# Graph network kernel: in the last merge turns ScalarE and GpSimd each build one of four picks, and GpSimd copies half of the rows

## The chip, the cores and the metric

The kernel runs on one core of one Trainium2 chip. The metric is the device time of one execution in microseconds (us), given as the median of the runs.

## The reference

There are 100,000 nodes with 32 features each and 50,000 edges, sorted by the node they end in (`dst`). Two layers are computed, each on a layer-normed and rectified copy `h` of the features:

```python
h = jnp.maximum(_layernorm(x), 0.0)
# layer 0: an edge network, then the maximum over the edges that end in a node
e = jnp.concatenate([h[src], h[dst], edge_attr], axis=-1)      # 96 features an edge
v = jax.nn.relu(e @ W1 + b1) @ W2 + b2                         # 96 -> 64 -> 32
x = x + jnp.maximum(jax.ops.segment_max(v, dst, num_segments=n), h)
h = jnp.maximum(_layernorm(x), 0.0)
# layer 1: the mean of the source rows over the edges that end in a node
x = x + jax.ops.segment_sum(h[src], dst, n) / jnp.maximum(deg, 1.0)[:, None]
```

## The kernel before

The edges lie in `J` = 49 groups of 1,024, each of 8 chunks of 128 edges (`C` = 392 chunks). The nodes lie in `NT` = 196 tiles of 512 (four nodes on each of 128 partitions), and all tiles of a float32 accumulator, `nodes`, stay on the chip.

The phases follow one another: tables from the sorted list; the first norm over all nodes; the edge network; and a third phase, which is the one that the change touches. In the third phase `edge_values` works out one value row for each edge of a group. It splits the row into three bfloat16 parts (`parts`, 96 columns for a chunk of edges), and the value of layer 1 is then summed into the node tiles.

That sum is a **merge** of the list of chunks and the list of tiles. A step takes one chunk and one tile. A table, `steps`, holds one word for each turn of 8 steps, with the chunk numbers packed in it. There are `M` = 74 turns, each with two halves (`f`) of four steps (`q`); the last turn has one half only. A half turn does the following:

- VectorE makes four **picks**: `pick[:, f, q, :]` is a 128 x 512 bfloat16 matrix that is 1 where the node number of a column equals the number (`rel`) that the edge of that partition wants. It is one `is_equal` for each step.
- ScalarE copies the parts of the four chunks into `step_rows[:, f, q, :]` (128 x 96) in `bring_rows`.
- TensorE multiplies, 48 small matrix products a half turn (4 steps x 4 node rows x 3 parts), into PSUM bank `f`.
- VectorE adds the bank, 128 columns a step, to the tile in `nodes`. Each add waits for the one before it.

The two halves alternate between two banks and two sets of buffers. TensorE starts half `f` of turn `t` when the bank's adds of turn `t - 1` are done (`added`), the rows are there (`rows_ready[f]`) and the picks are there (`pick2_ready[f]`). ScalarE starts its copies for a half when TensorE has finished with the buffers (`sum_ready[f]`).

During the first 48 turns the merge runs beside `edge_values`, with a turn for each group. GpSimd fetches rows with indirect transfers all this time and has nothing to do after its last one. From turn 48 (`J - 1`) on nothing but the merge is left. There VectorE's program is written out step by step (lines 950 to 966). It adds step `n` of turn `t` (`add_at`, line 888), works out the next address (lines 874, 961), makes pick `n` of turn `t + 1` (`pick_at`, line 879), and so on. ScalarE and TensorE run loops over the turns. SyncE stores finished tiles to HBM two groups a turn, behind the counter `added` (line 480).

Engines run their own programs in order, and a wait holds up everything behind it on that engine.

Of the kernel before, what the change touches and what calls it, by code (L numbers as in the profile page):

```python
# [7 lines left out]
BF16 = mybir.dt.bfloat16  # L8
I32 = mybir.dt.int32
ALU = mybir.AluOpType  # L10
ACT = mybir.ActivationFunctionType
# [6 lines left out]
NB = 8  # L18
# [4 lines left out]
HALF = 4  # L23
# [10 lines left out]
def gnn_kernel(nc, x, src, dst, edge_attr, W1, b1, W2, b2, out):  # L34
# [7 lines left out]
    N, D = x.shape  # L42
    E = src.shape[0]
    IN, HID = W1.shape
    J = -(-E // GE)
# [7 lines left out]
    M = -(-(C + NT - 1) // NB)  # L53
# [6 lines left out]
    EW = NB * D  # L60
# [18 lines left out]
    with ExitStack() as ctx:  # L79
# [3 lines left out]
        def sem(name):  # L83
            return ctx.enter_context(nc.semaphore(name))

        def sems(name, n=SLOTS):
            return [sem(f"{name}{u}") for u in range(n)]
# [4 lines left out]
        node_of = sb("node_of", [P, TILE], F16)  # L92
        rel = sb("rel", [P, STEPS])
# [3 lines left out]
        pick = sb("pick", [P, 2, HALF, TILE], BF16)  # L97
# [104 lines left out]
        assert YEARLY <= YLOW <= YKEPT < J  # L202


        pk = [scr[:, u * 3 * EW:(u + 1) * 3 * EW].rearrange("p (k w d) -> p k w d", w=3, d=D) for u in range(SLOTS)]
        best, cen2, sq2, val, rest = (scr[:, 6 * EW + k * EW:6 * EW + (k + 1) * EW].rearrange("p (k d) -> p k d", d=D)
                                      for k in range(5))
# [55 lines left out]
            "hi_ready", "rest_ready", "mid_ready", "parts_ready"))  # L263
        pick2_ready, sum_ready, added = sems("pick2_ready"), sems("sum_ready"), sem("added")
        rows_ready, out_stored = sems("rows_ready"), sem("out_stored")
        pool_held, sp_held = sem("pool_held"), sem("sp_held")

        block = ctx.enter_context(nc.Block())

        def cols(v, at, n):  # L270
            return v[:, at:at + n] if isinstance(at, int) else v[:, bass.ds(at, n)]
# [39 lines left out]
        def chunk_of(word, n):  # L311
            first = word & ((1 << FIELD) - 1)
            return (first + more_of(word, n) if n else first).with_bounds(min_val=0, max_val=C - 1)

        def tile_of(word, i, n, top=NT - 1):
            return (i * NB + n - chunk_of(word, n)).with_bounds(min_val=0, max_val=top)

        def pairs(eng, turn, turns=TURNS):
            turn(0, SLOTS)
# [170 lines left out]
        @block.gpsimd  # L490
        def _(pool):
            pool.iota(chunk_i, pattern=[[1, NB]], base=0, channel_multiplier=NB).then_inc(iotas_ready, 1)
            pool.iota(step_i, pattern=[[P, SB]], base=P - 1, channel_multiplier=-1).then_inc(iotas_ready, 1)
            pool.iota(j8_i, pattern=[[0, 1]], base=0, channel_multiplier=NB).then_inc(iotas_ready, 1)
            pool.iota(p_i, pattern=[[0, 1]], base=0, channel_multiplier=1).then_inc(iotas_ready, 1)
            pool.wait_ge(ident_zero, 2)
            pool.affine_select(out=ident, in_=ident, compare_op=ALU.not_equal, fill=1.0,
                               base=0, pattern=[[-1, P]], channel_multiplier=1).then_inc(ident_ready, 1)
            pool.affine_select(out=flip, in_=flip, compare_op=ALU.not_equal, fill=1.0,
                               base=1 - P, pattern=[[1, P]], channel_multiplier=1).then_inc(ident_ready, 1)  # L500
            pool.iota(tile_i, pattern=[[1, NT]], base=0, channel_multiplier=0).then_inc(iotas_ready, 1)
            pool.iota(node_i.rearrange("p (h n) -> p h n", h=H4), pattern=[[1, H4], [H4, P]], base=0,
                      channel_multiplier=0).then_inc(iotas_ready, 1)

            def gather(rows, table, index, j, landed):
                for k in range(NB):
                    c = j * NB + k
                    pool.indirect_dma_start(  # L508
                        rows(k), None, table,
                        bass.IndirectOffsetOnAxis(ap=index[:, c:c + 1], axis=0)).then_inc(landed, 16)  # L510

            def rows_of_dst(j):
                u, i = j % SLOTS, j // SLOTS
                if j > 1:
                    pool.wait_ge(gathered[u], 16 * NB * i)
                gather(lambda k: x_dst[:, j * NB + k, :], x, idx_dst, j, gathered[u])

            def rows_of_src(j):
                u, i = j % SLOTS, j // SLOTS
                if j > 1:  # L520
                    pool.wait_ge(gathered1[u], 16 * NB * i)
                gather(lambda k: xs_flat[:, j * AW + k * (D + 1):j * AW + (k + 1) * (D + 1)], x_aug, idx, j,
                       gathered1[u])

            pool.wait_ge(first_idx, 16)
            rows_of_dst(0)
            pool.wait_ge(idx_in, 32)
            for j in range(1, DFIRST):
                rows_of_dst(j)

            pool.wait_ge(src_in, 32)
            for u in range(SLOTS):
                pool.wait_ge(aug_out[u], 16 * (TURNS - u + (u == (J - 1) % SLOTS)))
            pool.wait_ge(y_low, 16 * YLOW)
            pool.sem_inc(pool_held, 1)
            for j in range(J):
                rows_of_src(j)
                if j + DFIRST < J:
                    rows_of_dst(j + DFIRST)

            for u in range(SLOTS):
                pool.wait_ge(cand_out[u], 16 * (TURNS - u))
            for u in range(SLOTS):
                pool.wait_ge(g_in[u], 16 * (TURNS - u))
            pool.wait_ge(low_out, 16)
            for j in range(J):
                r, i = j % RING, j // RING
                if j >= RING:
                    pool.wait_ge(best_ready, j - RING + 1)
                gather(lambda k: rows2[r][:, k, :], cand_dram, idx, j, gathered2[r])  # L550

        @block.vector
        def _(dve):
# [323 lines left out]
            def pick_at(t, n):  # L877
                f, q = n // HALF, n % HALF
                ins = dve.tensor_scalar(pick[:, f, q, :], node_of[:, :], rel[:, t * NB + n:t * NB + n + 1], None, ALU.is_equal)  # L879
                if q == HALF - 1:  # L880
                    ins.then_inc(pick2_ready[f], 1)

            def add_at(t, n, v):
# [70 lines left out]
            for t in range(J - 1, M):  # L954
                for n in range(NB if t < M - 1 else HALF):
                    add_at(t, n, place)
                    if t == M - 1 and n == HALF - 1:
                        break
                    tn, nn = (t, n + 1) if n < NB - 1 else (t + 1, 0)
                    word = step_word(dve, tn) if nn == 0 else word  # L960
                    dve.compute_val(chunk_of(word, nn))  # L961
                    if t + 1 < M - 1 or t + 1 < M and n < HALF:
                        pick_at(t + 1, n)
                    place = place_of(tn, nn, word)

        @block.scalar
        def _(act):
# [114 lines left out]
            def bring_rows(i, fresh=False, halves=2):  # L1082
                word = step_word(act, i)
                if fresh:
                    act.wait_ge(parts_ready, i + 1)
                for f in range(halves):
                    used(act, sum_ready[f], i)
                    for q in range(HALF):
                        ins = act.activation(step_rows[:, f, q, :], cols(parts, chunk_of(word, f * HALF + q) * (3 * D), 3 * D),  # L1089
                                             ACT.Copy)  # L1090
                    ins.then_inc(rows_ready[f], 1)
# [14 lines left out]
                third_phase(j)  # L1106
            two_parts(J - 1)
            bring_rows(J - 1, True)
            with act.Fori(J, M - 1) as i:
                bring_rows(i)  # L1110
            bring_rows(M - 1, halves=1)

        @block.tensor
        def _(pe):
# [73 lines left out]
                second_phase(j)  # L1188


            def sum_turn(i, halves=2):
                for f in range(halves):
                    if not (isinstance(i, int) and i == 0):
                        pe.wait_ge(added, (i - 1) * NB + (f + 1) * HALF)
                    pe.wait_ge(rows_ready[f], i + 1)
                    pe.wait_ge(pick2_ready[f], i + 1)
                    for q in range(HALF):
                        for h in range(H4):
                            for w in range(3):
                                ins = pe.matmul(sum_ps[f][:, (q * H4 + h) * D:(q * H4 + h + 1) * D],  # L1200
                                                pick[:, f, q, h * P:(h + 1) * P], step_rows[:, f, q, w * D:(w + 1) * D],
                                                start=w == 0, stop=w == 2)
                    ins.then_inc(sum_ready[f], 1)

            sum_turn(0)
            with pe.Fori(1, M - 1) as i:
                sum_turn(i)
            sum_turn(M - 1, halves=1)


_INS = ['x', 'src', 'dst', 'edge_attr_32', 'L0_gnn_W1', 'L0_gnn_b1', 'L0_gnn_W2', 'L0_gnn_b2']
# [17 lines left out]
```

## Time and profile before

| | |
|---|---|
| median of 3 runs | 1689.64 us (1687.15 to 1691.38) |
| the profiled execution's own time | 1692.03 us |
| its span, first to last instruction | 1690.2 us |
| VectorE busy | 1263.8 us, 75% |
| GpSimd busy | 1159.7 us, 69% |
| TensorE matmuls busy | 719.9 us, 43% |
| ScalarE busy | 413.3 us, 24% |
| mean granted TensorE clock | 0.643 of full speed |

The shares are averages over phases with different limits. For most of the span the chain of work that ended last runs through GpSimd's indirect transfers; the last tenth or so, in which GpSimd does nothing, has to be read by itself. Times in the rows further down are counted from the start of the span. "Busy" of one instruction runs from its start to its end, and neighbours on one engine overlap a little, so the distance from start to start is often shorter than the duration.

### The profile page before, as it was taken

How to read it: one execution, taken by the hardware profiler on the slowest of the kernel's cores; microseconds unless marked ns; L12 is line 12 of the kernel's file. 1: busy time of each engine (PE TensorE's matmuls, PEld its weight loads, DVE VectorE, ACT ScalarE, POOL GpSimd, SP SyncE). 2: the span in 40 equal slices, each digit the busy share in tenths (PEclk: the TensorE clock that was granted, in tenths of full speed). 3: DMA queues.
4: the chain of work that ended last, by engine and by line, in shares of the span. 5: the costliest groups of instructions: out<-in, count | busy, mean ns of one | idle time of the engine just before them, and what ended most of it. 6: DMA issues, size and time to landing. Idle time of an engine off the chain costs nothing.

```text
span 1690.2 us, 34923 instructions
## 1 busy us (share of the span) xinstructions
PE 719.9 (43%) x8542; PEld 503.1 (30%) x8558; DVE 1263.8 (75%) x3604; ACT 413.3 (24%) x1228; POOL 1159.7 (69%) x1188
## 2 busy tenths in 40 slices
PE   4678874000043336665655554122223222222565
PEld 2323331000032224444444333122222222222565
DVE  8589998889943337776777775587778877877898
ACT  0000002553211112221222221233333333433443
POOL 7777777777777777777777773777777777776000
PEclk9999998555565557766777776555555555555555
DMA  4264002884233336666666665522222222221244
GB/s 53 60 177 109 13 14 58 212 210 105 53 67 71 67 63 113 116 114 113 115 117 110 116 117 103 128 50 50 51 51 57 53 48 54 51 51 39 63 121 122
DMA packets 471801, 146.02 MB, mean 86 GB/s; under 512 B 312665, under 2 KB 471483, under 8 KB 471728
## 3 DMA queue, kind: packets, MB, share of 16 engines
q1 hardware_dynamic: 399818, 111.69, 28.4%
q0 software_dynamic: 37632, 19.54, 9.1%
q10 hardware_dynamic: 34278, 14.16, 3.0%
q14 instruction: 69, 0.57, 0.1%
q8 instruction: 4, 0.07, 0.0%
HBM read 82.74 MB, written 62.53 MB: 86 GB/s over the span
## 4 chain that ended last, share of the span: by engine, by line
POOL 67%; issue 24%; DVEq 3%; DVE 3%; DMA 1%; PE 1%; ACT 0%; POOLq 0%; SPq 0%; ACTq 0%
POOL xs L508 23%; POOL edges L508 23%; POOL nodes L508 22%; DVEq L961 1%; DVEq L874 1%; DVE nodes L888 1%; DMA edges<-in_dst 1%; DVE pick L879 1%; PE bank L1179 1%; DVEq L303 0%; DVE nodes L870 0%; DMA nodes<-x_and_last_edge,idx 0%; PE bank L1183 0%; DMA xs<-running_max,idx 0%; DVEq L870 0%
## 5 line engine op out<-in xcount | busy, mean ns | idle before, releaser
L508 POOL DMA_INDIRECT xs<-running_max,idx x392 | 386.7, 986 | 143.0 <-issue 119.2
L508 POOL DMA_INDIRECT edges<-in_x,edges x392 | 391.3, 998 | 126.4 <-issue 123.8
L508 POOL DMA_INDIRECT nodes<-x_and_last_edge,idx x392 | 379.9, 969 | 124.5 <-issue 124.5
L1200 PE MATMUL bank<-step_rows,pick 128*128 128x32 bf16 x7056 | 211.7, 188 | 429.6 <-DVE pick L693 358.6
L1179 PE MATMUL bank<-nodes,scr 128*128 128x256 f32 x588 | 245.2, 601 | 320.2 <-DVE nodes L797 320.2
L1200 PEld LDWEIGHTS bank<-step_rows,pick 128*128 128x128 bf16 x7056 | 200.3, 104 | 441.3 <-ACT step_rows L1089 246.4
L1179 PEld LDWEIGHTS bank<-nodes,scr 128*128 128x128 f32 x588 | 178.1, 312 | 384.4 <-issue 190.3
L693 DVE TENSOR_SCALAR pick<-node_of,edges 128x512 bf16<-128x512 f16 x592 | 177.9, 367 | 16.5 <-PE bank L1151 10.4
L1151 PE MATMUL bank<-pick,edges 128*128 128x512 bf16 x576 | 151.0, 386 | 46.8 <-DVE pick L693 46.3
L1089 ACT ACTIVATE step_rows<-edges 128x96 bf16 x588 | 148.1, 283 | 71.5 <-PE bank L1200 60.8
L693 DVE TENSOR_SCALAR pick<-node_of,rel 128x512 bf16<-128x512 f16 x392 | 144.0, 369 | 1.3 <-issue 1.3
L870 DVE TENSOR_TENSOR nodes<-nodes,bank 128x128 f32 x384 | 109.8, 286 | 33.4 <-issue 18.8
L775 DVE TENSOR_REDUCE st<-nodes 128x8 f32 (+1 forms) x49 | 20.5, 419 | 149.4 <-DMA nodes<-x_and_last_edge,idx 149.4
L1183 PE MATMUL bank<-nodes,scr 128*128 128x256 f32 x196 | 67.3, 475 | 133.7 <-ACT nodes L1057 132.9
L1151 PEld LDWEIGHTS bank<-pick,edges 128*128 (+1 forms) x592 | 56.2, 98 | 140.0 <-issue 96.1
L1183 PEld LDWEIGHTS bank<-nodes,scr 128*128 128x128 f32 x196 | 38.8, 220 | 165.0 <-ACT nodes L1057 159.4
L1049 ACT ACTIVATE nodes<-nodes 128x8 int32 (+1 forms) x49 | 10.5, 215 | 310.3 <-DMA nodes<-x_and_last_edge,idx 310.3
L915 DVE TENSOR_TENSOR scr<-xs,scr 128x256 f32<-128x256 f32 x49 | 20.8, 425 | 75.0 <-DMA xs<-running_max,idx 48.8
L879 DVE TENSOR_SCALAR pick<-node_of,rel 128x512 bf16<-128x512 f16 x196 | 69.2, 353 | 5.5 <-issue 2.9
L993 ACT ACT_TABLE_LOAD x1 | 1.3, 1283 | 281.5 <-DVE edges L736 281.5
L1078 ACT ACTIVATE edges<-scr 128x256 f32 (+1 forms) x49 | 20.4, 417 | 176.4 <-DVE scr L935 176.4
L888 DVE TENSOR_TENSOR nodes<-nodes,bank 128x128 f32 x204 | 57.7, 283 | 2.2 <-DVE nodes L888 1.0
(146 smaller groups left out, 1123.3 us busy)
## 6 DMA issues: line engine op xcount, KB each, us to landing
x_h_gain_of_edge<-nodes SPq DMA_DIRECT2D x147, 128.0 KB, 2.9
scr<-x_h_gain_of_edge SPq DMA_DIRECT2D x49, 384.0 KB
x_and_last_edge<-scr ACTq DMA_DIRECT2D x48, 264.0 KB, 3.0
nodes<-segment_masks SPq DMA_DIRECT2D x98, 128.0 KB
nodes<-in_x SPq DMA_DIRECT2D x48, 256.0 KB
out<-nodes SPq DMA_DIRECT2D x48, 256.0 KB
x_plus_h<-nodes SPq DMA_DIRECT2D x39, 256.0 KB, 2.7
nodes<-x_plus_h SPq DMA_DIRECT2D x39, 256.0 KB, 5.9
```

The source lines that it names most:

```text
L508: pool.indirect_dma_start(rows(k), None, table, bass.IndirectOffsetOnAxis(ap=index[:, c:c + 1], axis=0)).then_inc(landed, 16)
L693: ins = dve.tensor_scalar(pick[:, f, q, :], node_of[:, :], cols(table, i * NB + (f * HALF + q), 1), None, ALU.is_equal)
L775: dve.tensor_reduce(both[:, 0], XS, AX_X, ALU.add)
L870: dve.tensor_tensor(v, v, sum_ps[f][:, q * TW:(q + 1) * TW], ALU.add).then_inc(added, 1)
L879: ins = dve.tensor_scalar(pick[:, f, q, :], node_of[:, :], rel[:, t * NB + n:t * NB + n + 1], None, ALU.is_equal)
L888: dve.tensor_tensor(v, v, sum_ps[f][:, q * TW:(q + 1) * TW], ALU.add).then_inc(added, 1)
L915: dve.tensor_tensor(best, rows2[r], pk[u][:, :, 1], ALU.max).then_inc(best_ready, 1)
L1089: ins = act.activation(step_rows[:, f, q, :], cols(parts, chunk_of(word, f * HALF + q) * (3 * D), 3 * D), ACT.Copy)
L1151: ins = pe.matmul(t_ps[b][:, :], cols(mark, i * NB + (n - b * P), P), pick[:, f, q, :], start=begin and n == 0, stop=end and n == NB - 1)
L1179: ins = pe.matmul(hid_ps[:, w * EW:(w + 1) * EW], w1_sb[:, o, w, :], v, start=o == 0, stop=o == 2)
L1183: ins = pe.matmul(msg_ps, w2_sb[:, w, :], hid[:, w * EW:(w + 1) * EW], start=w == 0, stop=w == 1)
L1200: ins = pe.matmul(sum_ps[f][:, (q * H4 + h) * D:(q * H4 + h + 1) * D], pick[:, f, q, h * P:(h + 1) * P], step_rows[:, f, q, w * D:(w + 1) ...
```

## The change

It concerns turns 49 to 73 (`J` to `M - 1`), which have 49 half turns.

- VectorE makes only picks `q` = 0 and 1 of each half and signals after `q` = 1.
- ScalarE makes pick `q` = 2 in two activations: `Abs(rel - node)` into a scratch tile `apart[f]`, then `Relu(1 - apart)` into the pick. Of the four row copies it keeps `q` = 0 and 1.
- GpSimd copies rows `q` = 2 and 3, and makes pick `q` = 3 with the same `is_equal` that VectorE uses.
- ScalarE and GpSimd programs for these turns are written out and no longer loops over turns. TensorE waits for `act_share[f]` and `pool_share[f]` in place of `rows_ready[f]`.

```diff
+        apart = [scr[:, 6 * EW + f * EW:6 * EW + (f + 1) * EW].bitcast(BF16) for f in range(2)]
...
+        def late_halves():
+            return [(t, f) for t in range(J, M) for f in range(2 if t < M - 1 else 1)]
+
+        def copy_of(eng, t, n, word):
+            v = cols(parts, chunk_of(word, n) * (3 * D), 3 * D)
+            eng.lower_ap(v)
+            return v
...
+            pool.wait_ge(parts_ready, J)
+            for t, f in late_halves():
+                word = step_word(pool, t) if f == 0 else word
+                third, fourth = (copy_of(pool, t, f * HALF + q, word) for q in (2, 3))
+                pool.wait_ge(sum_ready[f], t)
+                pool.tensor_copy(step_rows[:, f, 2, :], third)
+                pool.tensor_copy(step_rows[:, f, 3, :], fourth)
+                pool.tensor_scalar(pick[:, f, 3, :], node_of[:, :], rel[:, t * NB + f * HALF + 3:t * NB + f * HALF + 4], None,
+                                   ALU.is_equal).then_inc(pool_share[f], 1)
...
             def pick_at(t, n):
...
-                if q == HALF - 1:
+                if q == 1:
                     ins.then_inc(pick2_ready[f], 1)
...
-                    if t + 1 < M - 1 or t + 1 < M and n < HALF:
+                    if n % HALF < 2 and (t + 1 < M - 1 or t + 1 < M and n < HALF):
                         pick_at(t + 1, n)
...
-            with act.Fori(J, M - 1) as i:
-                bring_rows(i)
-            bring_rows(M - 1, halves=1)
+            for k, (t, f) in enumerate(late_halves()):
+                word = step_word(act, t) if f == 0 else word
+                first, second = (copy_of(act, t, f * HALF + q, word) for q in (0, 1))
+                n = t * NB + f * HALF + 2
+                act.activation(apart[f], node_of[:, :], ACT.Abs, bias=rel[:, n:n + 1], scale=-1.0).then_inc(apart_ready, 1)
+                act.wait_ge(sum_ready[f], t)
+                act.activation(step_rows[:, f, 0, :], first, ACT.Copy)
+                act.activation(step_rows[:, f, 1, :], second, ACT.Copy)
+                act.wait_ge(apart_ready, k + 1)
+                act.activation(pick[:, f, 2, :], apart[f], ACT.Relu, bias=1.0, scale=-1.0).then_inc(act_share[f], 1)
...
-                    pe.wait_ge(rows_ready[f], i + 1)
+                    if late:
+                        pe.wait_ge(act_share[f], i - (J - 1))
+                        pe.wait_ge(pool_share[f], i - (J - 1))
+                    else:
+                        pe.wait_ge(rows_ready[f], i + 1)
                     pe.wait_ge(pick2_ready[f], i + 1)
...
-            with pe.Fori(1, M - 1) as i:
+            with pe.Fori(1, J) as i:
                 sum_turn(i)
-            sum_turn(M - 1, halves=1)
+            with pe.Fori(J, M - 1) as i:
+                sum_turn(i, late=True)
+            sum_turn(M - 1, halves=1, late=True)
```

## Rows read from the trace of the kernel before

**Rows 1.** The span in 40 equal slices: busy tenths of each engine.

```profile
DVE  8589998889943337776777775587778877877898
POOL 7777777777777777777777773777777777776000
```

**Rows 2.** Groups of instructions from 1576.0 to 1686.9 us: count, busy us, mean ns, idle before.

```profile
L879 DVE TENSOR_SCALAR pick<-node_of,rel 128x512 bf16<-128x512 f16 x196 | 69.2, 353 | 5.5 <-issue 2.9
L1089 ACT ACTIVATE step_rows<-edges 128x96 bf16 x192 | 48.6, 283 | 58.1 <-PE bank L1200 58.1
```

**Rows 3.** Timeline, the last turns' start and a half turn: start us, length us, engine.

```profile
1575.61 0.29 DVE L888 TENSOR_TENSOR nodes<-nodes,bank 128x128 f32 x1 [0.20 <-issue]
...
1600.56 0.28 DVE L888 TENSOR_TENSOR nodes<-nodes,bank 128x128 f32 x1
1600.78 0.35 DVE L879 TENSOR_SCALAR pick<-node_of,rel 128x512 bf16<-128x512 f16 x1
1601.05 0.28 DVE L888 TENSOR_TENSOR nodes<-nodes,bank 128x128 f32 x1
1601.45 0.35 DVE L879 TENSOR_SCALAR pick<-node_of,rel 128x512 bf16<-128x512 f16 x1
1601.74 0.29 DVE L888 TENSOR_TENSOR nodes<-nodes,bank 128x128 f32 x1
1602.01 0.35 DVE L879 TENSOR_SCALAR pick<-node_of,rel 128x512 bf16<-128x512 f16 x1
...
1606.54 1.44 PE L1200 MATMUL bank<-step_rows,pick 128*128 128x32 bf16 x48 [0.77 <-DVE pick L879]
...
1608.24 1.01 ACT L1089 ACTIVATE step_rows<-edges 128x96 bf16 x4 [1.26 <-PE bank L1200]
```

**Rows 4.** The chain that ended last, 1576 to 1690 us, shares by line.

```profile
by line: issue 36.6%; DVEq L961 16.4%; DVEq L874 13.6%; DVE nodes L888 13.4%; DVE pick L879 10.1%; DVEq L303 6.2%; DVEq L887 0.9%
```

**Rows 5.** Timeline, the end of the merge.

```profile
1682.91 0.35 DVE L879 TENSOR_SCALAR pick<-node_of,rel 128x512 bf16<-128x512 f16 x1
1683.19 0.29 DVE L888 TENSOR_TENSOR nodes<-nodes,bank 128x128 f32 x1
1683.41 1.44 PE L1200 MATMUL bank<-step_rows,pick 128*128 128x32 bf16 x48 [0.93 <-DVE pick L879]
1683.64 0.29 DVE L888 TENSOR_TENSOR nodes<-nodes,bank 128x128 f32 x1 [0.16 <-DVE nodes L888]
1684.10 0.29 DVE L888 TENSOR_TENSOR nodes<-nodes,bank 128x128 f32 x1 [0.17 <-DVE nodes L888]
1684.55 0.29 DVE L888 TENSOR_TENSOR nodes<-nodes,bank 128x128 f32 x1 [0.16 <-DVE nodes L888]
```

**Rows 6.** All activations of two 128 x 512 forms (whole span).

```profile
L1057 ACT ACTIVATE nodes<-bank,b_sb 128x512 f32<-128x512 f32 x49 | 33.6, 685 | 17.3 <-PE bank L1179 14.6 <-issue 2.5
L1051 ACT ACTIVATE nodes<-nodes 128x512 f32<-128x512 f32 x49 | 30.9, 631 | 72.1 <-DVE nodes L779 72.1
```

**Rows 7.** Timeline of GpSimd at the start: its only instructions over many columns.

```profile
2.28 0.29 POOL L499 TENSOR_SCALAR_AFFINE_SELECT edges<-edges 128x128 f32<-128x128 f32 x1
2.53 0.30 POOL L501 IOTA edges<- 128x196 int32 x1
2.78 0.57 POOL L502 IOTA edges<- 128x512 int32 x1
```

**Rows 8.** Picks on VectorE beside a busy and an idle GpSimd: ns min/median/max, first and last start.

```profile
L693 DVE TENSOR_SCALAR pick<-node_of,rel x392: 334/347/572, 1075.4 to 1575.1; 128x512 bf16<-128x512 f16 x196
...
L879 DVE TENSOR_SCALAR pick<-node_of,rel x196: 352/353/355, 1575.9 to 1682.9; 128x512 bf16<-128x512 f16 x196
```

**Rows 9.** Timeline at 1502 us, and one indirect transfer at 1485 us, GpSimd beside VectorE.

```profile
1502.38 0.95 POOL L508 DMA_INDIRECT xs<-running_max,idx  x1 [0.31 <-issue]
...
1502.93 0.51 DVE L693 TENSOR_SCALAR pick<-node_of,rel 128x512 bf16<-128x512 f16 x1
...
1485.22 1.18 POOL L508 DMA_INDIRECT xs<-running_max,idx  x1 [0.30 <-issue]
```

More of the change, by code:

```diff
@@ L265, in gnn_kernel @@
         rows_ready, out_stored = sems("rows_ready"), sem("out_stored")
+        act_share, pool_share, apart_ready = sems("act_share"), sems("pool_share"), sem("apart_ready")
         pool_held, sp_held = sem("pool_held"), sem("sp_held")
@@ L1188, in _, with sum_turn @@
                 second_phase(j)
-            def sum_turn(i, halves=2):
+            def sum_turn(i, halves=2, late=False):
                 for f in range(halves):
```

## The prediction

> **What bounds the kernel now.** I read the span in slices first, then only the stretch that the change touches: its groups of instructions, its timeline and its chain. The slices show GpSimd at work until about nine tenths of the span and idle in the last three slices, while VectorE is eight to nine tenths busy there [rows 1]. So the engine that gets new work is free, and the merge's tail is short: from the first add at 1575.61 us to the last one that follows a pick, 1683.19 us, 107.58 us for 196 steps of 0.549 us [rows 3, 5], or 4.39 us for a turn of eight. Everything that can be won or lost lies in these 24.5 turns. 0.1 us a turn is 2.45 us, and 0.3% of the time is 5.07 us, which is about what a measurement can tell here.
>
> The groups put VectorE's picks at 196 x 353 ns = 69 us [rows 2], which invites the sum "half of them gone, 35 us saved". The timeline says otherwise. A step from add to add takes 0.49 us (1600.56 to 1601.05), 0.27 us of it from a pick to the next add [rows 3], though pick and add last 0.35 and 0.28 us: they overlap. The chain of the stretch runs mostly through VectorE's queue: its address work (lines 961, 874, 303) and "issue" have 73%, the adds and picks only 24% [rows 4]. It is a chain of issuing, not of arithmetic.
>
> **What a removed pick gives back.** The rows at the end show it without any estimate. After the last pick the adds follow one another bare, at 1683.19, 1683.64, 1684.10 and 1684.55: 0.455 us apart, with 0.16 us of waiting for the add before [rows 5]. Each add waits for its predecessor, and the pick had filled that wait. So a removed pick saves 0.49 - 0.455 = 0.035 us and not 0.353.
>
> A turn of the kernel before, without stalls: 8 x 0.49, plus 0.18 for the load of the next word (1601.05 to 1601.45 is 0.40 where 1600.78 less 0.49 would give 0.22), plus 0.07 at each of the two steps that first wait for a bank (1601.45 to 1602.01 is 0.56) [rows 3]. That is 4.24; the measured 4.39 has 0.15 of scattered issue stalls. After the change: four steps with a pick, 1.96; three bare, 1.365; the bare one with the word load, where the queue counts, 0.49 + 0.18 - 0.11 (the share of a step in which a pick is issued, an estimate from 0.22 between an add and a pick) = 0.56; and 0.14. That is 4.03, with the same stalls 4.18. **The most that VectorE can give is 0.21 us a turn, 5.2 us in all.**
>
> **ScalarE.** It swaps two copies for Abs and Relu. Four copies take 1.01 us [rows 3], two 0.53. The nearest rows for 512 columns are 685 ns with a bias read from memory and 631 ns without [rows 6]. A half turn is 0.685 + 0.53 + 0.63 = 1.85 us, 3.7 a turn, under the 4.18 above. If both took 685 ns it is 3.8. The Abs comes before the wait, so from the release of the buffers to the finished pick it is 0.53 + 0.63 = 1.16 us, less than GpSimd's part below. I cost it at nothing: what hides it is VectorE's half turn of 2.1 us. Without that cover a turn would be 3.7 us.
>
> **TensorE and SyncE.** TensorE waits for two semaphores where it waited for one; by the 0.07 us of VectorE's double wait that is 0.07 a half turn if it lies on the path, and nothing if the word came earlier. It loses the wait for picks 2 and 3 of VectorE. TensorE starts 0.50 us after the last pick began before (1682.91 to 1683.41), and now about 0.42 us after the last add began (0.28 plus the 0.14 or so that lie between the end of the pick, 1683.26, and TensorE's start) [rows 5]. SyncE's stores wait for the same counts of adds. GpSimd's new work stands behind its last transfer and a wait for the last parts; nothing queues behind it.
>
> **GpSimd.** The trace has no copy and no compare on it. The nearest row that reads and writes is 0.29 us for 128 columns, started 0.25 us before the next; those that only write take 0.30 us for 196 and 0.57 for 512 [rows 7]. The writing ones grow by 0.86 ns a column. From the first row, with the 0.13 us that are then fixed (0.30 - 196 x 0.86 ns), 1.27 ns a column. A copy of 96 columns is then 0.25 us, a pick 0.78 us, and the three together 0.25 + 0.25 + 0.78 less two overlaps of 0.05: **1.18 us**. Low: 0.21, 0.21 and 0.57 by the writing rows, 0.89 us. High: no fixed part in the 0.29 us and no overlap won, 0.29 + 0.29 + 4 x 0.29, less 0.1: 1.65 us. I take 1.18, since a copy and a compare read as the first row does. Its register work (a word load and two addresses) comes ahead of its wait.
>
> **The collision.** Does a pick on VectorE run beside GpSimd? With GpSimd idle all 196 picks take 352 to 355 ns; beside its transfers the same instruction goes up to 572 [rows 8], for example 0.51 us at 1502.93 inside a transfer, while another transfer was stretched from 0.95 to 1.18 us beside VectorE [rows 9]. So they hold each other up. A transfer touches the chip's memory only in part of its 0.95 us, so the stretch of 0.2 us is a lower bound for an instruction that reads and writes all the time.
>
> The Trainium skill, SBUF — State Buffer, section "Who interferes with whom", says that GpSimd shares a pair of ports with VectorE, and that one of VectorE's two-port instructions, `tensor_scalar` among them, and a GpSimd instruction lock each other out for the whole length of the one that came first. By that rule the turn is the 4.49 us worked out next; by a stretch of 0.2 us on two picks a turn it would be 4.03 + 0.4 = 4.43 without stalls. The trace agrees in kind, with 572 against 355 ns, and does not settle which.
>
> Take the whole lock. Set 0 at the start of the last add of half `f`. TensorE starts at 0.42. What waits for its end starts 1.70 after its start (1606.54 to 1608.24) [rows 3], so GpSimd starts at 2.12 and is done at 3.30. VectorE meanwhile runs the other half and comes back to the bank's first add at 1.89 + 0.455 = 2.35, and to its first pick at 2.62. GpSimd's long pick started at 2.52, so VectorE stands until 3.30, and in order behind it stand the next three adds. From there 0.27 to the second add, 0.49 and 0.455 to the last: 1.215. The turn is 3.30 + 1.215 = 4.51, say **4.5 us**; with the 0.15 of stalls 4.65. If GpSimd's pick comes a little after VectorE's, the two change places and the second pick of VectorE waits: the same end within 0.1. Against 4.39 that is +0.26 x 24.5 = **+6.4 us**, on the profiled execution's 1692.03 us 1698.4. The median of the runs shown, 1689.64, lies 2.4 lower: 1696.0 us. The bounds of GpSimd's cost give -0.29 and +0.47 a turn against this, -0.7 and +17.9 us in all: 1688.9 and 1707.5.
>
> **Rivals.**
>
> 1. *No collision that matters; faster.* VectorE's picks and GpSimd's instructions interleave, and the turn is 4.18: -5.2 us, 1684.4. For it: GpSimd's transfers cost most picks nothing (median 347). Against: the 572. It decides where GpSimd's three instructions stay under 0.92 us (4.39 - 0.15 - 2.12 - 1.215 = 0.905), or the lock holds for less than an instruction. Chance 0.16.
> 2. *Lock, but a quick GpSimd; even.* Three instructions in 0.89 to 1.05 us: -0.7 to +3 us, 1689 to 1693. The Trainium skill, GPSIMD Engine Reference, section 4.1, calls its one-input instructions roughly line-rate, which for 512 columns at its 1.2 GHz would be about 0.43 us and would put the case here. Chance 0.2.
> 3. *GpSimd is the bound; clearly slower.* A compare that gives a 16-bit result from 16-bit input could take twice the row I used, 1.56 us; the three are then 1.96 us, the turn 2.12 + 1.96 + 1.215 + 0.15 = 5.45, +26 us, 1716. Everything above 1.5 us belongs here. Nothing in the trace excludes it. Chance 0.2.
> 4. *The forecast*, three instructions between 1.05 and 1.5 us: +3 to +14 us. Chance 0.44.
>
> **How the numbers follow.** Slower by over 5 us: rival 3 and most of the forecast, 0.48. Faster by over 5 us: about two thirds of rival 1, 0.12. The rest, 0.4, is within 0.3%. The range goes from rival 1 to the upper bound with a little of rival 3: 1684 to 1711.
>
> **What would show it.** In the changed kernel bare adds stand 0.455 us apart; steps of the tail average 0.57 us or more; the first pick of a half on VectorE lasts or waits well over 0.353, up to about 1 us, always beside GpSimd's `is_equal`; GpSimd's copies take 0.25 and its pick 0.78 us; ScalarE is busy some 1.8 us a half turn and waits for TensorE; the stretch before 1575 us is unchanged. I am wrong if GpSimd's pick is far from 0.78, if picks on VectorE keep 353 ns beside it, or if TensorE waits for GpSimd rather than for VectorE's adds.

## The result: slightly slower, and the profile after

The changed kernel takes 1692.8 us in the median of 20 runs (1687.5 to 1697.5), the kernel before 1689.23 us (1684.66 to 1692.81, 20 runs). The ratio is 1.0023 with a 95% interval of 1.0014 to 1.0033, which is 3.9 us. The forecast was 1696.0 us and 6.4 us, and the stated range of 1684 to 1711 us holds the time. The change is slower, by 0.23%, which is less than the 0.3% that the prediction took as its limit between "slower" and "the same".

The groups of instructions of the changed kernel from 1576 to 1690 us: count, busy us, mean ns, idle before and what ended it.

```profile
L569 POOL TENSOR_SCALAR pick<-node_of,rel 128x512 bf16<-128x512 f16 x48 | 75.3, 1568 | 0.0
L1231 PE MATMUL bank<-step_rows,pick 128*128 128x32 bf16 x2344 | 71.2, 188 | 39.0 <-DVE nodes L908 38.2 <-POOL pick L569 0.7
L908 DVE TENSOR_TENSOR nodes<-nodes,bank 128x128 f32 x199 | 55.8, 280 | 19.7 <-DVE nodes L908 17.7 <-issue 0.2
L899 DVE TENSOR_SCALAR pick<-node_of,rel 128x512 bf16<-128x512 f16 x96 | 47.0, 489 | 1.2 <-issue 1.2
L1133 ACT ACTIVATE scr<-node_of,rel 128x512 bf16<-128x512 f16 x47 | 33.5, 714 | 0.4 <-issue 0.4
L1138 ACT ACTIVATE pick<-scr 128x512 bf16<-128x512 bf16 x48 | 29.4, 613 | 0.0
L567 POOL COPY step_rows<-edges 128x96 bf16 x47 | 13.4, 285 | 11.6 <-PE bank L1231 11.5
L568 POOL COPY step_rows<-edges 128x96 bf16 x47 | 12.6, 267 | 0.0
```

Against [rows 2], half of the picks are gone from VectorE, and the remaining 96 last 489 ns in place of 353. ScalarE's two steps take 714 and 613 ns, near the estimates (685 and 631). GpSimd's copies take 285 and 267 ns (estimate 250). Its pick takes 1568 ns, twice the 780 of the estimate. The three add up to about 2.1 us a half turn. TensorE waits for VectorE's adds (38.2 us) and hardly ever for GpSimd (0.7 us).

The lengths of single picks, minimum, median and maximum, and the first and last start of the adds. Lines 899 and 908 are VectorE's pick and add, line 569 GpSimd's pick:

```profile
L899 DVE TENSOR_SCALAR pick<-node_of,rel x98: 339/466/765, 1573.9 to 1683.5; 128x512 bf16<-128x512 f16 x98
...
L908 DVE TENSOR_TENSOR nodes<-nodes,bank x204: 267/286/290, 1573.7 to 1688.1; 128x128 f32 x102
...
L569 POOL TENSOR_SCALAR pick<-node_of,rel x49: 1557/1563/1670, 1572.1 to 1682.2; 128x512 bf16<-128x512 f16 x49
```

Against [rows 8], where no pick beside an idle GpSimd took more than 355 ns, a pick now takes up to 765. The last turns, from the first add of turn 48 to the last add, are 114.4 us long (1573.7 to 1688.1). Before they were 111.0 us, 1575.6 to 1686.6. Without the 3.4 us of bare adds at the very end that is 4.53 us a turn against 4.39, 24.5 times: 3.4 us, which is nearly all of the 3.9 us. This length, called **the tail** from here on, comes from one profiled execution of each kernel and does not contain the 8 to 10 us by which whole runs scatter. How far it would differ from one execution to the next was not measured. Wherever a ratio of several runs stands beside it below, the two differences agree within 1.5 us.

Two half turns of the changed kernel, in order of time (start us, length us):

```profile
1582.48 1.57 POOL L569 TENSOR_SCALAR pick<-node_of,rel 128x512 bf16<-128x512 f16 x1
1582.53 1.46 PE L1231 MATMUL bank<-step_rows,pick 128*128 128x32 bf16 x48 [0.57 <-DVE nodes L908]
...
1582.89 0.29 DVE L908 TENSOR_TENSOR nodes<-nodes,bank 128x128 f32 x1 [0.42 <-DVE nodes L908]
1583.16 0.35 DVE L899 TENSOR_SCALAR pick<-node_of,rel 128x512 bf16<-128x512 f16 x1
1583.43 0.28 DVE L908 TENSOR_TENSOR nodes<-nodes,bank 128x128 f32 x1
1583.65 0.54 DVE L899 TENSOR_SCALAR pick<-node_of,rel 128x512 bf16<-128x512 f16 x1
...
1584.11 0.59 DVE L908 TENSOR_TENSOR nodes<-nodes,bank 128x128 f32 x2
...
1585.03 1.46 PE L1231 MATMUL bank<-step_rows,pick 128*128 128x32 bf16 x48 [1.04 <-DVE nodes L908]
...
1586.56 0.26 POOL L567 COPY step_rows<-edges 128x96 bf16 x1 [0.49 <-PE bank L1231]
...
1587.01 1.57 POOL L569 TENSOR_SCALAR pick<-node_of,rel 128x512 bf16<-128x512 f16 x1
...
1587.40 0.44 DVE L899 TENSOR_SCALAR pick<-node_of,rel 128x512 bf16<-128x512 f16 x1
...
1587.96 0.76 DVE L899 TENSOR_SCALAR pick<-node_of,rel 128x512 bf16<-128x512 f16 x1
...
1588.64 0.59 DVE L908 TENSOR_TENSOR nodes<-nodes,bank 128x128 f32 x2
```

The pick at 1583.16 starts 0.68 us into GpSimd's pick and lies wholly inside it, yet takes its usual 0.35 us. So GpSimd's instruction does not shut VectorE's out for its whole length. But the one at 1583.65, 1.17 us into it, takes 0.54; the one 0.39 us in (1587.40) takes 0.44, the one 0.95 us in (1587.96) 0.76. Of the 98 picks, 92 start inside a pick of GpSimd, and nearly all of these follow one pattern. Those that start up to about 0.45 us into GpSimd's pick end 0.83 us into it, whenever they started. Those that start between 0.47 and 0.85 us in take 0.35. Those that start between 0.95 and about 1.3 us in nearly all end 1.7 us into it. **There are two holds with a gap between them.** If a held pick then runs its usual 0.35 us, the holds are over at roughly 0.48 and 1.36 us into GpSimd's pick (an estimate, 0.83 and 1.71 less 0.35).

The chain that ended last, by line, from 1576 to 1690 us, which answers to [rows 4]:

```profile
by line: issue 35.2%; DVE nodes L908 25.4%; DVEq L981 17.5%; DVEq L894 13.0%; DVE pick L899 5.8%; DVEq L907 0.9%; DVEq L305 0.8%
```

It still runs through VectorE and its queue, and names neither GpSimd nor ScalarE. A hold hides in it as a longer instruction of VectorE, not as a wait for GpSimd: a collision leaves no releaser.

### The profile page after: what moved, and what is told of

Same layout as the page of the kernel before. It is cut to its first block, busy times and chain, and to the rows that moved or that the text cites. A ratio compares the mean times of both kernels' runs of the same rounds, so it can differ in the third digit from the quotient of the medians.

```text
span 1691.8 us, 34901 instructions
## 1 busy us (share of the span) xinstructions
PE 712.1 (42%) x8542; PEld 498.3 (29%) x8558; DVE 1253.0 (74%) x3506; ACT 442.1 (26%) x1228; POOL 1259.2 (74%) x1335
## 4 chain that ended last, share of the span: by engine, by line
POOL 67%; issue 24%; DVE 3%; DVEq 2%; DMA 1%; PE 1%; ACT 0%; SPq 0%; ACTq 0%; POOLq 0%
POOL xs L518 23%; POOL edges L518 23%; POOL nodes L518 22%; DVE nodes L908 2%; DVEq L981 1%; DVEq L894 1%; DMA edges<-in_dst 1%; PE bank L1206 1%; DVE pick L899 0%; DMA nodes<-x_and_last_edge,idx 0%; DVE nodes L890 0%; DMA xs<-running_max,idx 0%; PE bank L1210 0%; DVEq L890 0%; ACT nodes L1077 0%
## 5 line engine op out<-in xcount | busy, mean ns | idle before, releaser
L1206 PE MATMUL bank<-nodes,scr 128*128 128x256 f32 x588 | 236.8, 583 | 319.4 <-DVE nodes L817 319.4
L1206 PEld LDWEIGHTS bank<-nodes,scr 128*128 128x128 f32 x588 | 173.5, 304 | 381.8 <-issue 189.7
L713 DVE TENSOR_SCALAR pick<-node_of,rel 128x512 bf16<-128x512 f16 x392 | 144.9, 371 | 1.3 <-issue 1.3
L1210 PE MATMUL bank<-nodes,scr 128*128 128x256 f32 x196 | 66.7, 471 | 141.0 <-ACT nodes L1077 141.0
L1109 ACT ACTIVATE step_rows<-edges 128x96 bf16 x392 | 98.5, 283 | 10.8 <-issue 10.1
L1210 PEld LDWEIGHTS bank<-nodes,scr 128*128 128x128 f32 x196 | 38.8, 219 | 169.8 <-ACT nodes L1077 165.8
L569 POOL TENSOR_SCALAR pick<-node_of,rel 128x512 bf16<-128x512 f16 x49 | 76.8, 1568 | 0.0
```

The costliest lines, as they stand in the source:

```text
L569: pool.tensor_scalar(pick[:, f, 3, :], node_of[:, :], rel[:, t * NB + f * HALF + 3:t * NB + f * HALF + 4], None, ALU.is_equal).then_inc(po ...
L713: ins = dve.tensor_scalar(pick[:, f, q, :], node_of[:, :], cols(table, i * NB + (f * HALF + q), 1), None, ALU.is_equal)
L1206: ins = pe.matmul(hid_ps[:, w * EW:(w + 1) * EW], w1_sb[:, o, w, :], v, start=o == 0, stop=o == 2)
L1210: ins = pe.matmul(msg_ps, w2_sb[:, w, :], hid[:, w * EW:(w + 1) * EW], start=w == 0, stop=w == 1)
```

## The experiments

The names in brackets are those of the runs. Every figure of a tail is from the run's trace. A turn is (tail - 3.4) / 24.5. In the kernels with less address work the bare adds at the end take 2.5 to 2.8 us and not 3.4, so their turns are up to 0.04 us longer than this gives.

**1. Picks left out** (half_left_out). What is a removed pick worth, if nobody has to make it? The kernel before, with

```diff
-                if q == HALF - 1:
+                if q == 1:
...
-                    if t + 1 < M - 1 or t + 1 < M and n < HALF:
+                    if n % HALF < 2 and (t + 1 < M - 1 or t + 1 < M and n < HALF):
```

> The kernel before with picks 2 and 3 of the last 49 half turns left out altogether (nobody makes them; the sums there use old picks). Measured in the trace of before: 110.99 us from the first add of turn 48 to the last add. Issue theory (a turn is set by VectorE's queue, where a pick costs 0.035 us beside its add): 98 x 0.035 plus the word load that fits into a bare step, 0.21 us a turn, so 106 us and a time about 5 us (0.3%) lower. Rival, busy time (a pick costs its 0.353 us): 76 us and 34.6 us lower. Rival, TensorE's loop (last add to start 0.42, 1.83 to the next first add, 2.25 us a half turn with the other half beside it) allows 4.0 us a turn and less, and does not come in.

Measured: tail 106.9 us, 4.22 us a turn; ratio 0.9973 (0.9962 to 0.9985), 4.6 us faster. This is the most the change could have given: 4.1 us of tail for 98 picks that cost 34.6 us of busy time, 0.042 us each. The theory of issue stands; the sum over busy time is out by a factor of eight. The prediction had 4.18. Step by step, from the starts of the adds in the two traces, the saving is not spread evenly: the step after each half's third add falls from 0.49 or 0.50 us to 0.41 or 0.43, and the step after the fourth add stays (0.53 and 0.53, 0.72 and 0.70). The 0.035 us is right as a mean of both and not for each.

**2. GpSimd's pick shortened** (pool_pick_128). The changed kernel with

```diff
-                pool.tensor_scalar(pick[:, f, 3, :], node_of[:, :], rel...
+                pool.tensor_scalar(pick[:, f, 3, 0:P], node_of[:, 0:P], rel...
```

> The changed kernel, but GpSimd's pick makes 128 of the 512 columns (the other columns keep old values). If its 1.56 us grow with the columns (3.05 ns each) it takes 0.4 to 0.5 us. In the changed kernel a pick of VectorE that starts less than 0.45 us into GpSimd's pick ends only 0.83 us into it, one that starts 0.95 to 1.34 us into it ends 1.71 us into it, and between them they are not held up; with a quarter of the columns the two holds shrink or merge: picks of 0.35 to 0.55 us, 4.25 to 4.4 us a turn, 107.5 to 111.5 us from the first add of turn 48 to the last. If the turn came from something else than the collision it stays at 114.

```profile
L569 POOL TENSOR_SCALAR pick<-node_of,rel x49: 595/602/687, 1570.6 to 1673.2; 128x128 bf16<-128x128 f16 x49
```

This row of its trace shows 0.60 us for 128 columns, where I expected 0.4 to 0.5. With 1.56 for 512 that is 2.5 ns a column and 0.28 us besides. The tail is 106.9 us, just below the expected 107.5, and the same as with the picks left out (106.9). The one run took 1684.41 us. So all of the other new work (ScalarE's Abs and Relu, the copies on GpSimd, one more semaphore, the longer programs) costs nothing that the tail shows, and **the length of GpSimd's pick costs the whole 7.5 us** between 106.9 and 114.4.

**3. One share at a time** (pool_copies_only, act_copies_only). In the first VectorE takes GpSimd's pick back (`if n % HALF != 2`, signal after `q` = 3) and GpSimd only copies. In the second VectorE takes ScalarE's pick back (`if n % HALF < 3`, signal after `q` = 2) and ScalarE only copies.

```diff
-                pool.tensor_copy(step_rows[:, f, 3, :], fourth)
-                pool.tensor_scalar(pick[:, f, 3, :], node_of[:, :], rel[...], None, ALU.is_equal).then_inc(pool_share[f], 1)
+                pool.tensor_copy(step_rows[:, f, 3, :], fourth).then_inc(pool_share[f], 1)
```

> The changed kernel, but VectorE makes picks 0, 1 and 3 and GpSimd only copies rows 2 and 3 (two copies of 0.27 us); ScalarE has its pick 2 still. The trace of the changed kernel has 114.39 us from the first add of turn 48 to the last, 4.53 us a turn. Collision theory (GpSimd's 1.56 us pick holds VectorE's picks up, 0.14 us each): without it 4.03 + 2 x 0.035 + 0.15 of stalls = 4.25 us a turn, with small collisions of the copies up to 4.35; 107.5 to 110 us, and 1 to 3.5 us faster than the kernel before. Rival, ScalarE (Abs and Relu, 1.87 us of work a half turn) sets the changed turn: stays at 114 us, 3.5 us slower than before.

Measured: tail 109.2 us, 4.32 a turn; ratio 0.9988 (0.9976 to 1.0), 2.0 us faster, at the edge of what the runs can tell. VectorE's picks have a median of 354 ns and a maximum of 470, so the copies alone hold up little. ScalarE as the bound is excluded.

> The changed kernel, but VectorE makes picks 0, 1 and 2 and ScalarE only copies rows 0 and 1; GpSimd as in the change, two copies and a pick of 1.56 us. Collision theory: one more pick in each half to be held up, 0.14 + 0.035 each, 0.35 us a turn: 4.88 us, 121 to 123 us from the first add of turn 48 to the last, some 10 us slower than before. Rival, GpSimd's own 2.1 us a half turn sets the turn (4.2 to 4.5) and VectorE only fills in: unchanged at 114 us. Rival, ScalarE sets it: falls under 114 us.

Measured: tail 118.0 us, 4.68 a turn (4.88 expected); ratio 1.0034 (1.002 to 1.0048), 5.7 us slower. The collision theory has the direction, and with 0.15 us a turn less than half of the expected 0.35: of VectorE's third picks, median 354 ns, only one in 49 is held up. The second ones have a median of 511 ns. GpSimd's own work as the bound (114 us, unchanged) is excluded, and ScalarE again.

**4. VectorE's address work left out** (fixed_tiles). The changed kernel with

```diff
-                    dve.compute_val(chunk_of(word, nn))
...
-                    place = place_of(tn, nn, word)
+                    place = cols(nodes, (NT + nn % 3) * TW, TW)
```

> The changed kernel with VectorE's address work of the last turns left out: it adds to three spare tiles in fixed order, so the sums of these turns go to the wrong place; the word load stays. Issue theory (VectorE's queue, some 0.3 us of address work a step, sets the turn): a bare add follows in about 0.3 us in place of 0.455 and the turn falls until GpSimd's 2 x 2.1 = 4.2 us holds it: 104 to 107 us from the first add of turn 48 to the last where the changed kernel has 114.4. My prediction's reading (a bare add waits 0.16 us for the add before): bare adds stay 0.455 apart. Rival, GpSimd's work sets the changed turn: stays within 1 us of 114.4.

Measured: tail 99.9 us, 3.94 a turn, 1677.35 us in one run. That is lower than the 104 to 107 us expected, which had reckoned with 2.1 us a half turn of GpSimd. VectorE's timeline of it, and GpSimd's for the same stretch:

```profile
1601.15 0.47 DVE L899 TENSOR_SCALAR pick<-node_of,rel 128x512 bf16<-128x512 f16 x1
1601.54 0.27 DVE L908 TENSOR_TENSOR nodes<-nodes,bank 128x128 f32<-128x128 f32 x1
1601.73 0.58 DVE L899 TENSOR_SCALAR pick<-node_of,rel 128x512 bf16<-128x512 f16 x1
1602.23 0.99 DVE L908 TENSOR_TENSOR nodes<-nodes,bank 128x128 f32<-128x128 f32 x3
1603.13 0.47 DVE L899 TENSOR_SCALAR pick<-node_of,rel 128x512 bf16<-128x512 f16 x1
```

```profile
1601.45 1.59 POOL L569 TENSOR_SCALAR pick<-node_of,rel 128x512 bf16<-128x512 f16 x1
1602.99 0.26 POOL L567 COPY step_rows<-edges 128x96 bf16 x1
1603.19 0.26 POOL L568 COPY step_rows<-edges 128x96 bf16 x1
1603.44 1.59 POOL L569 TENSOR_SCALAR pick<-node_of,rel 128x512 bf16<-128x512 f16 x1
```

Three bare adds take 0.99 us, 0.35 apart and not 0.455. What held the bare adds in [rows 5] was the address work in the queue and not, as the prediction has it, the wait for the add before; the profile names the add as the releaser, presumably because its semaphore came last among the events that it sees. GpSimd now works without a pause, 1.99 us from one pick to the next (1601.45 to 1603.44), and sets the turn.

**5. A table of addresses** (tile_table, tile_table_shared, tile_table_after). Experiments 1 and 4 point to the queue, so a kernel that gives the right result was built with less of it. A row of 592 offsets is worked out once in the tables' phase (a step's number less its chunk, times the width of a tile), and VectorE loads eight of them a turn.

```diff
+        tiles = sb("tiles", [1, STEPS], I32)
...
+            pool.iota(tiles[:, :], pattern=[[1, STEPS]], base=0, channel_multiplier=0).then_inc(iotas_ready, 1)
...
+            link(dve.tensor_tensor(tiles[...], tiles[...], a_row, ALU.subtract))
+            link(dve.tensor_scalar(tiles[:, :], tiles[:, :], float(TW), None, ALU.mult))
...
-                    word = step_word(dve, tn) if nn == 0 else word
-                    dve.compute_val(chunk_of(word, nn))
+                    here = places_of(tn) if nn == 0 else here
...
-                    place = place_of(tn, nn, word)
+                    place = at_place(here[nn])
```

> The kernel before (four picks on VectorE), but the tile offsets of all steps are worked out once in the tables' phase, and VectorE loads the eight of a turn with one load in place of the word and its shifts, additions and bounds at every step. Issue theory: the step falls from 0.49 us to what pick and add need between them, 0.19 + 0.27 = 0.46 us by the steps with fixed tiles, and the 0.15 of stalls and the 0.18 of the load stay: 3.7 to 4.1 us a turn, 94 to 103 us from the first add of turn 48 to the last where the kernel before has 111.0; 8 to 16 us faster. Rival, a load of eight costs what the shifts did: 111 us and no change. Rival, TensorE's loop: it allows 3.45 us a turn with a pick left out and about 3.7 with four, and would hold the turn at 3.9.

Measured, on the kernel before: tail 101.4 us, 4.00 a turn; **ratio 0.9935 (0.9917 to 0.9954)**, 1678.55 us in the median against 1688.58. It beats both kernels by about 10 us or more, with every pick still on VectorE. Its timeline, and the chain of its tail by line:

```profile
1622.18 0.28 DVE L893 TENSOR_TENSOR nodes<-nodes,bank 128x128 f32 x1
1622.38 0.35 DVE L884 TENSOR_SCALAR pick<-node_of,rel 128x512 bf16<-128x512 f16 x1
1622.64 0.28 DVE L893 TENSOR_TENSOR nodes<-nodes,bank 128x128 f32 x1
```

```profile
by line: DVE nodes L893 46.9%; issue 23.6%; DVE pick L884 22.2%; DVEq L959 4.9%; DVEq L966 2.2%; DVEq L892 0.5%
```

A step is 0.46 us, and adds and picks now have 69% of the chain where they had 24% [rows 4]. Only now is VectorE bound mostly by its instructions. The bare adds at the end of this kernel, which go to the right tiles, settle what held them in [rows 5]:

```profile
1672.21 1.25 DVE L893 TENSOR_TENSOR nodes<-nodes,bank 128x128 f32 x4
```

Four adds in 1.25 us are 0.32 us apart, each still waiting for the one before.

> The same table of offsets with the work shared as in pool_copies_only (VectorE picks 0, 1 and 3, ScalarE pick 2 by Abs and Relu, GpSimd two copies). With the queue relieved a pick taken off VectorE is worth 0.46 - 0.30 = 0.16 us and not 0.035: 6 x 0.46 + 2 x 0.30 + 0.2 = 3.6 us a turn, but ScalarE's two half turns of 1.87 us hold it at about 3.75: 92 to 97 us from the first add of turn 48 to the last; 14 to 18 us faster than before and 3 to 6 faster than tile_table. Rival, a picked-off pick is still worth 0.035: within 2 us of tile_table.

Measured: tail 99.9 us, 3.94 a turn; ratio 0.9941 (0.9922 to 0.9961). This expectation missed. Taking a pick away gains 1.5 us of tail, as the rival had it, and nothing that the time shows. Where the gain goes can be read on VectorE, whose profile shows a single wait for TensorE in the tail, of 0.5 us. From tile_table, the load of eight offsets, which stands ahead of the pick:

```profile
1620.94 0.28 DVE L893 TENSOR_TENSOR nodes<-nodes,bank 128x128 f32 x1
1621.45 0.35 DVE L884 TENSOR_SCALAR pick<-node_of,rel 128x512 bf16<-128x512 f16 x1 [0.23 <-issue]
```

And from tile_table_shared:

```profile
1617.42 0.60 DVE L911 TENSOR_TENSOR nodes<-nodes,bank 128x128 f32 x2
1618.39 0.35 DVE L902 TENSOR_SCALAR pick<-node_of,rel 128x512 bf16<-128x512 f16 x1 [0.37 <-issue]
```

The two steps without a pick do fall, from 0.46 to 0.31 us on average. But the step with the load of eight offsets grows from 0.80 to 0.95 us, which fits a load that begins only with the last bare add (both at 1617.74 us), where in tile_table it begins 0.13 us before the add at 1620.94. The first pick of the second half, beside GpSimd's copies, costs 0.08 us more. The expectation had counted 0.2 us for the load; it holds the queue for 0.60. TensorE is close behind: the chain from 1575 to 1665 us runs through it for 29%. Whether another place for the load would bring the gain back was not tested.

> The same table in the changed kernel. GpSimd's two copies and pick, 1.99 us a half turn back to back as with fixed tiles, then set the turn at 4.0 us: 99 to 101 us from the first add of turn 48 to the last, 10 us faster than the kernel before, but slower than tile_table_shared. Rival, GpSimd's pick holds VectorE up so that the turn stays over 4.2: 103 us or more.

Measured: tail 113.2 us, 4.48 a turn; ratio 1.0015 (1.0001 to 1.0029). This missed too. Relief of the queue, worth 9.6 us to the kernel before, is worth 1.2 us to the changed one. So there the queue is not what sets the turn, though it has most of the chain.

**6. What sets the changed turn** (tile_table_after_128). The same kernel, with GpSimd's pick cut to 128 columns as in experiment 2.

> The changed kernel with the table of tile offsets, which stayed at 113.1 us from the first add of turn 48 to the last where 100 was expected, and with GpSimd's pick cut to 128 of 512 columns (the others keep old values; it took 0.60 us in place of 1.56). If the two holds of GpSimd's long pick kept that kernel slow, both the cover and the hold go: the turn falls under 4.0 us, 93 to 99 us. If something else in the changed hand-over does (two semaphores, the unrolled programs), it stays over 107.

Measured: tail 94.8 us, 3.73 a turn, 1674.49 us in one run. With the long pick 113.2, with the short one 94.8: the two holds and the length of GpSimd's pick cost 18 us once nothing else is in the way. Compare 7.5 us in experiment 2. The steps show that it is the holds: with the long pick the step after each half's second add takes 0.86 us on average, with the short one 0.46. Twice that difference, 0.80 us, is about the 0.75 by which the turns differ.

**7. Another order on GpSimd** (pick_first, tile_table_pick_first). The pick ahead of the two copies, so that VectorE's picks meet it at another place.

```diff
+                pool.tensor_scalar(pick[:, f, 3, :], ...).then_inc(pool_share[f], 1)
                 pool.tensor_copy(step_rows[:, f, 2, :], third)
-                pool.tensor_copy(step_rows[:, f, 3, :], fourth)
-                pool.tensor_scalar(pick[:, f, 3, :], ...).then_inc(pool_share[f], 1)
+                pool.tensor_copy(step_rows[:, f, 3, :], fourth).then_inc(pool_share[f], 1)
...
-                        pe.wait_ge(pool_share[f], i - (J - 1))
+                        pe.wait_ge(pool_share[f], (i - (J - 1)) * 2)
```

> The changed kernel with GpSimd's pick ahead of its two copies. VectorE's picks then meet GpSimd's pick 0.48 us later in its course. In the changed kernel a first pick starts about 0.4 us and a second 1.0 to 1.2 us into it; now about 0.9 and 1.4 or more. If only the place in its course counts (free from 0.47 to 0.85, held from 0.95 on until 1.36), first picks are lightly or not held and second ones held for 0.1 us or by the copies: 4.25 to 4.45 us a turn, 107.5 to 112.5 us from the first add of turn 48 to the last. Rival, the whole of GpSimd's 2.1 us counts and not its order: stays at 114.

Measured: tail 111.5 us, 4.41 a turn (expected 4.25 to 4.45); ratio 1.0007 (0.9994 to 1.002). Nothing but the order differs from the changed kernel, and 2.9 us of tail come back: the median pick falls from 466 to 359 ns, though some picks still take up to 784. The number was met and not the way to it: it is each half's first pick that is held (median 536 ns), which was expected to be nearly free, and the second that mostly is not (359).

> The same order in the changed kernel with the table of tile offsets (113.1 us). If the order decides, the turn falls to GpSimd's 4.0 us: 99 to 104 us. If GpSimd's 2.1 us hold up VectorE wherever they lie, it stays at 111 or more.

Measured: tail 107.1 us, 4.23 a turn, between the two answers; the one run took 1690.12 us, within the scatter of the kernel before. The order gives 6.1 us of tail, and not the 13 that would leave GpSimd as the bound. Picks still take 0.5 to 0.77 us where they start 0.93 us or more into GpSimd's. The place within GpSimd's pick counts, and the order alone does not keep all picks out of the holds.

## Why the prediction was right in sign and range, point by point

- **What bounds the tail.** Right for the kernel before: VectorE's queue, not its arithmetic. Experiment 1 (4.22 where the sum said 4.18) and experiment 5 (10 us from lighter address work) show it. That half of the picks is worth 5 us and not 35 was the step that kept the forecast on the side of slower.
- **Why a bare add needs 0.455 us.** The number was right, the cause was wrong. It is the address work (0.35 us without it in experiment 4, 0.32 with the table in experiment 5), not the wait for the add before. In the changed kernel bare adds are not 0.455 us apart either, as the prediction wanted to see, but 0.30 behind a held pick (1584.11 to 1584.41). For this change it made no difference. For what to do next it makes all the difference.
- **ScalarE, TensorE and SyncE at nothing.** Right: 106.9 us with their new work and 106.9 without (experiments 1 and 2). The sum for ScalarE, 1.85 us a half turn, compares with 0.714 + 0.613 + two copies of 0.28 and 0.27, 1.88.
- **GpSimd's three instructions, 1.18 us.** This step failed. They take 1.99 us back to back, since the pick takes 1.56 and not 0.78; the slope is 2.5 ns a column where the one row of 128 columns gave 1.27. It lies beyond the upper bound of 1.65 that I had worked out, and it is the value of rival 3 almost to the digit (1.56 and 1.96). The row that I scaled was another operation on another type, and could give no bound. The prediction had named this as a sign of being wrong: a pick on GpSimd far from 0.78 us.
- **The collision.** It exists and it makes the changed turn longer, as forecast (experiments 2, 6 and 7). But its form was wrong: GpSimd's pick has two holds and a gap of about 0.4 us in which VectorE's picks start and run at full speed. The Trainium skill, SBUF — State Buffer, section "Who interferes with whom", has the second one blocked until the first has finished; this trace does not agree, with 0.35 us for a pick at 1583.16 inside a pick of GpSimd from 1582.48 to 1584.05. What it says of the pair itself, that such instructions contend, the trace bears out with 765 against 355 ns. The trace of the kernel before already had such a hold with a place: of the 305 picks from 1075 to 1575 us that start inside a transfer of GpSimd, the 140 in its first 0.45 us are never held, while 56 that start 0.49 to 0.70 us into it are, and these end 1.06 us into it or later, as the one of [rows 9] does. That row was read as a length alone, and the whole lock was taken.
- **The sum.** Errors cancelled. The forecast had VectorE's first pick stand until 1.18 us after GpSimd's start and the last add begin 1.215 us later, 2.40 in all. What happened in a typical half turn is that the first pick is lightly held, and the second until the end of the second hold; from GpSimd's first copy at 1586.56 (its long pick starts at 1587.01) the last add of the half begins at about 1588.94, 2.38 us later. The terms ahead of it were off in opposite ways: TensorE starts 0.62 us after the last add began (1584.41 to 1585.03; about 0.35 in the other half) and not 0.42, GpSimd 1.53 after TensorE (to 1586.56) and not 1.70. The prediction's own sum gives 4.51 us where one sentence of it has 4.49. By that sum a whole lock with the real 1.99 us would be about what rival 3 has, 5.45 us a turn and +26 us; no lock at all with the real length would be about experiment 1's 4.22 and -4 us. Both are estimates, and no run shows them. The turn came out at 4.53 where 4.65 was forecast, +3.4 where +6.4 was. The forecast is near for a reason that is partly luck, and rivals 2 and 3 were drawn along the length alone, where length and lock act together.
- **Rivals.** "No collision that matters" is excluded by experiment 2. "GpSimd is the bound" has the length right and the time wrong: GpSimd still waits 11.5 us for TensorE in the tail, and TensorE only 0.7 us for it. Only without VectorE's address work (experiment 4) does GpSimd set the turn.

What stays open: why GpSimd's pick holds VectorE's at two places and not at one or throughout, and what settles the phase between the two engines. In experiment 4 the same picks and adds settled into 3.94 us a turn, in tile_table_after, where VectorE loads eight offsets a turn, into 4.48.

## What to carry to other kernels

Before moving work off a busy engine, look for a place where it already runs without that work; the few bare adds at the end of the trace priced the removed picks at about a tenth of their busy time. Where an engine's chain is mostly queue and issue, take register work out of the queue (10 us here, for one small table) rather than instructions off the engine. A duration on an engine that has not run the operation has to be called unknown by a factor of two or more, and where two engines may collide, look at which part of the one instruction meets the other: sort the lengths of the shorter one by where it starts in the longer one. Here the trace of the kernel before held that answer for GpSimd's transfers.

## What the runs showed of the hardware that was not expected

- GpSimd's `is_equal` from float16 to bfloat16 with a value for each partition takes 0.60 us for 128 columns and 1.56 for 512; its copy of 96 bfloat16 columns 0.26 to 0.32 us. VectorE makes the same 512 columns in 0.353 us, ScalarE in 0.71 + 0.61 us by Abs and Relu.
- A pick of VectorE beside it takes 0.35 to 0.77 us by where it starts: it ends 0.83 us into GpSimd's pick if it starts in the first 0.45 us, about 1.7 us into it if it starts after 0.95, and is free between. GpSimd's pick itself grows at most from 1.56 to 1.67 us in the changed kernel.
- After a held pick the second add follows the first 0.30 us later (1584.11 to 1584.41) and not 0.455, which fits a queue that worked out the address while the pick was held. Of the 13 us by which 96 picks grew (489 less 353 ns each), 7.5 reached the tail.
- Loading one word into registers holds VectorE's queue for 0.30 us, loading eight words 0.60 us. The address work of one step before was five register instructions of 0.036 to 0.075 us.
